# Every fourth B product of a selective scan made by GpSimd in SBUF

**Profiler page.** How to read it: one execution, slowest core, us unless ns; L and a number is a source line. 1 busy time by engine, 2 the same in 40 slices (tenths; PEclk the granted TensorE clock), 3 DMA queues, 4 the chain that set the end, 5 groups by cost and what they waited for, 6 DMA issues and landing times. The chain is left out here.

```text
span 5031.4 us, 51782 instructions
## 1 busy us (share of the span) xinstructions
PE 4006.5 (80%) x17598; PEld 2183.0 (43%) x17598; DVE 3423.3 (68%) x3696; ACT 1874.1 (37%) x2761; POOL 2043.8 (41%) x1173
## 2 busy tenths in 40 slices
PE   5577766787577757768986999999968968889968
PEld 3233333333233323325553666666644535555522
DVE  6799878997899779973552323232354977777756
ACT  4444353445444544432332222222245742222235
POOL 4377646774577547752552000000064643333300
PEclk9799988999899979999887999999989988998879
DMA  4045524553255214554655545454364221221221
GB/s 148 19 157 163 158 75 133 161 163 112 89 166 164 71 46 154 163 171 130 224 188 217 175 164 175 164 175 164 127 223 148 77 103 48 67 66 57 67 73 66
DMA packets 283722, 655.65 MB, mean 130 GB/s; under 512 B 33619, under 2 KB 162051, under 8 KB 279875
## 3 DMA queue, kind: packets, MB, share of 16 engines
q1 hardware_dynamic: 262514, 573.73, 35.1%
q0 software_dynamic: 16128, 66.07, 3.7%
q10 hardware_dynamic: 4944, 14.22, 0.7%
HBM read 500.34 MB, written 153.58 MB: 130 GB/s over the span
## 5 line engine op out<-in xcount | busy, mean ns | idle before, releaser
L781 POOL TENSOR_TENSOR c_hc<-c_h,c_cb 128x768 f32<-128x768 f32 x576 | 1042.7, 1811 | 448.4 <-DVE c_h L762 434.3
L689 PE MATMUL c_py<-c_hc,ss2d_ident 128*128 128x512 f32 (+1 forms) x2304 | 893.1, 510 | 315.0 <-POOL c_hc L781 314.5
L689 PEld LDWEIGHTS c_py<-c_hc,ss2d_ident 128*128 128x128 f32 x2304 | 395.2, 190 | 793.7 <-POOL c_hc L781 508.3
L762 DVE TENSOR_TENSOR_SCAN c_h<-c_a,c_carry,c_pb 128x768 f32<-128x768 f32 x384 | 691.4, 1801 | 0.0
L709 ACT ACTIVATE c_a<-ss2d_dt,ss2d_aneg 128x768 f32<-128x768 f32 x576 | 537.0, 933 | 315.5 <-DVE c_h L762 284.4
L754 DVE TENSOR_TENSOR c_pb<-c_pb,ss2d_du 128x768 f32<-128x768 f32 x576 | 542.0, 942 | 37.7 <-PE c_pb L675 36.8
L1320 PE MATMUL m_ph<-m_xt,m_wt 128*128 128x384 f16 x2916 | 493.1, 327 | 1.9 <-DMA m_wt<-wsp 1.6
L1606 POOL DMA_INDIRECT g_ye<-yd,l_yat x72 | 77.9, 1082 | 1023.2 <-DVEq L1522 1003.0
L1334 PE MATMUL m_py<-m_wt,m_hh 128*128 128x384 f16 x1944 | 478.3, 326 | 0.0
L1368 ACT ACTIVATE m_act_out<-m_ph,m_b 128x384 f32<-128x384 f32 x324 | 170.2, 577 | 713.0 <-PE m_ph L1320 713.0
L1320 PEld LDWEIGHTS m_ph<-m_xt,m_wt 128*128 128x128 f16 x2916 | 282.2, 98 | 182.5 <-issue 4.1
(11 more groups left out here) (322 smaller groups left out, 7006.0 us busy)
## 6 DMA issues: line engine op xcount, KB each, us to landing
c_cb<-cd SPq DMA_DIRECT2D x384, 384.0 KB, 3.5
m_wt<-wsp SPq DMA_DIRECT2D x54, 2304.0 KB, 8.7
c_cb<-cd SPq DMA_DIRECT2D x384, 192.0 KB, 3.4
xs<-a_zero SPq DMA_DIRECT2D x51, 576.0 KB, 7.3
o_wc<-in_wm POOLq DMA_DIRECT2D x24, 768.0 KB, 8.1
wsp<-o_ws POOLq DMA_DIRECT2D x24, 768.0 KB, 5.1
xbc<-v_out SPq DMA_DIRECT2D x14, 1152.0 KB, 4.6
m_xg<-xs SPq DMA_DIRECT2D x27, 576.0 KB, 8.1
```

What stands on the lines that cost most here:

```text
L689: ins = nc.tensor.matmul(py[:, top:end], ident[:, :], hc[m % ABUFS][:, top:end], start=False, stop=n == NS - 1)
L762: nc.vector.tensor_tensor_scan(h[m % HBUFS][:, :], a[m % ABUFS][:, :], pb[m % BBUFS][:, 0:SEG], carry[:, n:n + 1] if seg else 0.0, ALU.mul ...
L781: nc.gpsimd.tensor_tensor(hc[m % ABUFS][:, :], h[m % HBUFS][:, :], cb[m % HBUFS][:, :], ALU.mult).then_inc(weighed, 1)
```

**Old kernel.**

| of the kernel before | |
|---|---|
| median of three runs | 5039.79 us |
| the profiled execution | 5034.22 us, span 5031.4 us |
| VectorE busy in the span | 3423.3 us (68%) |
| GpSimd busy in the span | 2043.8 us (41%) |
| TensorE busy in the span | 4006.5 us (80%) |
| one scan stage and its edges, 241 to 642 us (401 us): VectorE, GpSimd, TensorE busy | 380.65, 275.81, 311.23 us |

**Computes.**

```python
def step(h, inp):
    u_t, dt_t, B_t, C_t = inp
    h = h * jnp.exp(dt_t[..., None] * A) + (dt_t * u_t)[..., None] * B_t[:, :, None, :]
    y_t = jnp.einsum('bkdn,bkn->bkd', h, C_t)
    return (h, y_t)
```

**Change tried.** Of every four steps, the last takes its B product from GpSimd: a DMA repeats the row of B over 128 partitions of an SBUF tile, and GpSimd multiplies the tile by `du` in place, four steps ahead. TensorE spreads no row for that step and VectorE makes no product. Its scan reads the decay and the product from SBUF; all decays stay in two SBUF buffers. For this the projection stage stores the rows of B as well as those of C. GpSimd's product with C is written over the row of C, of which there are now six buffers, and the sums of y run three steps behind the scan where it was one.

```diff
-                sp.dma_start(cd.rearrange("b n l -> n b l")[:, :, cols(q)], xd[q % 2][NS:BC, :, :]).then_inc(c_out[q % 2], 16)
+                sp.dma_start(cd.rearrange("b n l -> n b l")[:, :, cols(q)], xd[q % 2][0:BC, :, :]).then_inc(c_out[q % 2], 16)
...
-ABUFS, BBUFS, HBUFS = 2, 3, 4
+ABUFS, BBUFS, HBUFS, CBUFS, POOL_EVERY, LAG = 2, 3, 4, 6, 4, 3
...
+        def by_pool(m):
+            return m % POOL_EVERY == POOL_EVERY - 1
...
+            def b_row(m):
+                turn = pool_turn(m)
+                if turn >= 2:
+                    sp.wait_ge(scanned, m - 2 * POOL_EVERY + 1)
+                repeat(bb[turn % 2], place(m)[2], m, bb_in[turn % 2])
...
+                if m >= CBUFS:
+                    sp.wait_ge(summed, m - CBUFS + 1)
+                repeat(cb[m % CBUFS], NS + n, m, c_in[m % CBUFS])
+                if by_pool(m) and m + POOL_EVERY < STEPS:
+                    b_row(m + POOL_EVERY)
...
-                if m + 2 < STEPS:
+                if m + 2 < STEPS and not by_pool(m + 2):
                     spread(m + 2)
-                if m:
-                    gather(m - 1)
-            gather(STEPS - 1)
+                if m >= LAG:
+                    gather(m - LAG)
+            for m in range(STEPS - LAG, STEPS):
+                gather(m)
...
             def scan(m):
                 _, seg, n = place(m)
-                dve.wait_ge(fed, m + 1)
+                if by_pool(m):
+                    dve.wait_ge(pool_fed, pool_turn(m) + 1)
+                    source = bb[pool_turn(m) % 2][:, :]
+                else:
+                    dve.wait_ge(fed, dve_turn(m) + 1)
+                    source = pb[m % BBUFS][:, 0:SEG]
...
-                nc.vector.tensor_tensor_scan(h[m % HBUFS][:, :], a[m % ABUFS][:, :], pb[m % BBUFS][:, 0:SEG],
+                nc.vector.tensor_tensor_scan(h[m % HBUFS][:, :], rate(m), source,
                                              carry[:, n:n + 1] if seg else 0.0, ALU.mult, ALU.add).then_inc(scanned, 1)
...
             for m in range(STEPS):
-                if m + 1 < STEPS:
+                if m + 1 < STEPS and not by_pool(m + 1):
                     feed(m + 1)
                 scan(m)
...
+            def feed(m):
+                turn = pool_turn(m)
+                b_arrived[turn % 2] += 16 if place(m)[0] < 2 else 32
+                pool.wait_ge(bb_in[turn % 2], b_arrived[turn % 2])
+                nc.gpsimd.tensor_tensor(bb[turn % 2][:, :], bb[turn % 2][:, :], cols(du, m), ALU.mult).then_inc(pool_fed, 1)
+
+            feed(POOL_EVERY - 1)
             for m in range(STEPS):
                 ct, seg, n = place(m)
...
+                if by_pool(m) and m + POOL_EVERY < STEPS:
+                    feed(m + POOL_EVERY)
...
-                if m >= ABUFS:
-                    pool.wait_ge(summed, m - ABUFS + 1)
                 pool.wait_ge(scanned, m + 1)
-                nc.gpsimd.tensor_tensor(hc[m % ABUFS][:, :], h[m % HBUFS][:, :], cb[m % HBUFS][:, :], ALU.mult).then_inc(weighed, 1)
+                nc.gpsimd.tensor_tensor(cb[m % CBUFS][:, :], h[m % HBUFS][:, :], cb[m % CBUFS][:, :], ALU.mult).then_inc(weighed, 1)
```

More of the change, by code:

```diff
@@ L605, in ss2d_scan @@
     with Stage(nc, f"c{k}") as s:
-        a, hc = ([s.sb(f"{x}{v}", [P, SEG]) for v in range(ABUFS)] for x in ("a", "hc"))
-        h, cb = ([s.sb(f"{x}{v}", [P, SEG]) for v in range(HBUFS)] for x in ("h", "cb"))
+        a, bb = ([s.sb(f"{x}{v}", [P, SEG]) for v in range(2)] for x in ("a", "bb"))
+        h = [s.sb(f"h{v}", [P, SEG]) for v in range(HBUFS)]
+        cb = [s.sb(f"cb{v}", [P, SEG]) for v in range(CBUFS)]
         carry = s.sb("carry", [P, NS])
@@ L610, in ss2d_scan @@
         py = s.ps("py", [P, 2 * BANK])
-        c_in = [s.sem(f"c_in{v}") for v in range(HBUFS)]
+        c_in = [s.sem(f"c_in{v}") for v in range(CBUFS)]
+        bb_in = [s.sem(f"bb_in{v}") for v in range(2)]
         win, wh, wl, taps, bias, alog = parts
         win_in, w_hi = s.sem("win_in"), s.sem("w_hi")
-        b_ready, fed, a_ready, scanned, weighed, summed, whole, kept, ordered = (s.sem(x) for x in (
-            "b_ready fed a_ready scanned weighed summed whole kept ordered".split()))
+        b_ready, fed, pool_fed, a_ready, scanned, weighed, summed, kept, ordered = (s.sem(x) for x in (
+            "b_ready fed pool_fed a_ready scanned weighed summed kept ordered".split()))
         block = s.block()
@@ L622, in place, with pool_turn, dve_turn, rate @@
             return m // (SEGS * NS), m // NS % SEGS, m % NS
+        def by_pool(m):
+            return m % POOL_EVERY == POOL_EVERY - 1
+        def pool_turn(m):
+            return m // POOL_EVERY
+        def dve_turn(m):
+            return m - (m + 1) // POOL_EVERY
+        def rate(m):
+            return a[m % ABUFS][:, :]
         def cols(t, m):
@@ L646, in _, with repeat @@
         def _(sp):
+            def repeat(tile, row, m, signal):
+                ct, seg, _ = place(m)
+                for top, end, b in ((0, P, ct),) if ct < 2 else ((0, REST, 0), (REST, P, 1)):
+                    sp.dma_start(tile[top:end, :], cd[b, row:row + 1, seg * SEG:(seg + 1) * SEG].to_broadcast([end - top, SEG])
+                                 ).then_inc(signal, 16)
+            def b_row(m):
[3 more added lines that the diff above has]
+                repeat(bb[turn % 2], place(m)[2], m, bb_in[turn % 2])
+            b_row(POOL_EVERY - 1)
             for m in range(STEPS):
                 ct, seg, n = place(m)
[L649 to L654, removed]
+                if m >= CBUFS:
[3 more added lines that the diff above has]
+                    b_row(m + POOL_EVERY)
                 if m in (SEGS * NS + NS, 2 * SEGS * NS + NS):
@@ L688, in gather @@
                 for top, end in PIECES:
-                    ins = nc.tensor.matmul(py[:, top:end], ident[:, :], hc[m % ABUFS][:, top:end], start=False, stop=n == NS - 1)
+                    ins = nc.tensor.matmul(py[:, top:end], ident[:, :], cb[m % CBUFS][:, top:end], start=False, stop=n == NS - 1)
                 ins.then_inc(summed, 1)
@@ L708, in decay @@
                     keep(m - ABUFS)
-                nc.scalar.activation(a[m % ABUFS][:, :], cols(dt, m), ACT.Exp, scale=aneg[:, ct, n:n + 1]).then_inc(a_ready, 1)
+                nc.scalar.activation(rate(m), cols(dt, m), ACT.Exp, scale=aneg[:, ct, n:n + 1]).then_inc(a_ready, 1)
             def keep(m):
@@ L729, in _ @@
                 decay(m)
-                if n == 2 and m > NS:
+                if n == 4 and m > NS:
                     evict(m // NS - 1)
@@ L752, in feed @@
             def feed(m):
-                dve.wait_ge(b_ready, m + 1)
+                dve.wait_ge(b_ready, dve_turn(m) + 1)
                 nc.vector.tensor_tensor(pb[m % BBUFS][:, 0:SEG], pb[m % BBUFS][:, 0:SEG], cols(du, m), ALU.mult).then_inc(fed, 1)
@@ L772, in _ @@
         def _(pool):
-            arrived = [0] * HBUFS
+            arrived, b_arrived = [0] * CBUFS, [0] * 2
+            def feed(m):
[4 more added lines that the diff above has]
+            feed(POOL_EVERY - 1)
             for m in range(STEPS):
                 ct, seg, n = place(m)
-                arrived[m % HBUFS] += 16 if ct < 2 else 32
-                pool.wait_ge(c_in[m % HBUFS], arrived[m % HBUFS])
-                if m >= ABUFS:
-                    pool.wait_ge(summed, m - ABUFS + 1)
+                if by_pool(m) and m + POOL_EVERY < STEPS:
+                    feed(m + POOL_EVERY)
+                arrived[m % CBUFS] += 16 if ct < 2 else 32
+                pool.wait_ge(c_in[m % CBUFS], arrived[m % CBUFS])
                 pool.wait_ge(scanned, m + 1)
-                nc.gpsimd.tensor_tensor(hc[m % ABUFS][:, :], h[m % HBUFS][:, :], cb[m % HBUFS][:, :], ALU.mult).then_inc(weighed, 1)
+                nc.gpsimd.tensor_tensor(cb[m % CBUFS][:, :], h[m % HBUFS][:, :], cb[m % CBUFS][:, :], ALU.mult).then_inc(weighed, 1)
                 if m == FETCH + 14 and after is not None:
@@ L2458, in program @@
     xs, wsp, yd = dram("xs", ROOM, 2 * D, dt=F16), dram("wsp", CHUNKS, P, 2, HID, dt=F16), dram("yd", EG * G, D)
-    ss2d(nc, c, w, x, y, xs, dram("cd", IMAGES, NS, L))
+    ss2d(nc, c, w, x, y, xs, dram("cd", IMAGES, BC, L))
     sz, dt_raw, xbc, x3 = dram("sz", T, DIN), dram("dt_raw", P, NT, HEADS), dram("xbc", CT, P, T), dram("x3", T, D)
```

**Effect.** The edit cost 0.53% of the run time.

The changed kernel takes 5068.83 us (median of five runs, 5054.81 to 5072.28), against 5039.79 us before: a ratio of 1.0053, with a 95% interval of 1.0039 to 1.0067. It is slower by 29 us, where 88 us had been forecast.

The account below looks back on a forecast made before the run. GpSimd was to set the pace: five products, 9.06 us, plus 1.72 us lost to the scan, about 10.9 with gaps, 0.6 over 10.28 us; 144 times, about 90 us lost on 5040. Forecast 5128 us, range 5055 to 5190.

Parts of the forecast that it names:

- VectorE bounds the stage, and a product taken from it is worth 0.85 us: Scan stages: VectorE is slowest at 10.28 us per four steps; one product less makes it 9.43 us.
- the case without turns: Scan stages, four steps: VectorE 9.43 us, GpSimd 9.06 us; VectorE would still bound and 122 us would go.
- the other side: The kernel gets faster, 5040 - 122 = 4918 us; chance of faster 0.23.
- the slow scan: Every fourth step's scan reads slowly enough that GpSimd runs beside it; strongest way to 4918 us.
- Lag, buffers and store are off the path, and TensorE gets less work: The sums' lag of three, six C buffers and larger row store are off the path; TensorE's work shrinks; no size given.
- The scan takes turns with GpSimd, as a subtraction in the projection stage did: Every fourth scan, with two SBUF inputs, excludes GpSimd, like a subtraction that took 3.25 us instead of 0.95.
- GpSimd then needs about 10.9 us for four steps and sets the pace: Scan stages: GpSimd's 9.06 + 1.72 = 10.78 us, about 10.9 with gaps, replaces 10.28; about 90 us lost.
- the time lost to the scan: Every fourth step: GpSimd loses the whole scan, 1.72 us, besides its five products.
- an allowance for gaps: A few hundredths of a microsecond between GpSimd's instructions, taking four steps from 10.78 to about 10.9 us, an estimate.
- VectorE's wait, up to 1.81 us: Ahead of every fourth step's scan VectorE stands waiting up to 1.81 us, while GpSimd sets the pace.

**Why the forecast had the direction and missed the size.**

The main cause of the outcome is shown: the scan that reads both long operands from SBUF and GpSimd's products take turns. In the changed kernel, where the stage repeats itself, that scan took 2.87 us and GpSimd's product behind it 3.27 us. With nothing altered but the place of the decay, PSUM instead of SBUF, both took 1.81 to 1.82 us, and the kernel took 4913.86 us instead of 5068.83. The turns thus cost 155 us, and a change that would have won 127 lost 29.

That the scan is slow by itself once both operands lie in SBUF is ruled out by the changed kernel's own trace. Where such a scan came up just as GpSimd's product ended, 0.15 us before 1698.83, it took 1.79 us (start us, us, engine, line):

```profile
1697.01 1.82 POOL L822 TENSOR_TENSOR c_cb<-c_h,c_cb 128x768 f32<-128x768 f32 x1
...
1698.68 1.79 DVE L795 TENSOR_TENSOR_SCAN c_h<-c_a,c_carry,c_bb 128x768 f32<-128x768 f32 x1
```

The Trainium skill says in "SBUF — State Buffer" (Who interferes with whom) that a VectorE instruction with two SBUF inputs contends with a GpSimd instruction that reads SBUF, and that the port pair they share is an exclusive lock. The trace agrees for this scan: where it took 2.87 us it ended 1.62 us after GpSimd's product did, and GpSimd's next product was longer by 1.46 us.

Point by point:

- *VectorE bounds the stage, and a product taken from it is worth 0.85 us.* Right. With the decay in PSUM four steps took 9.42 us, where the forecast had 9.43 for the case without turns. The time that the forecast gave for the other side, 4918 us, is within 5 us of what that kernel took, though by another way than the slow scan that the forecast had named for it.
- *Lag, buffers and store are off the path, and TensorE gets less work.* Right. With lag, buffers and store kept and no product of B made by GpSimd, the kernel took 5036.05 us against 5041.0 before (a ratio of 0.9984 to 1.0003). TensorE's smaller work was not tested by itself.
- *The scan takes turns with GpSimd, as a subtraction in the projection stage did.* Right, for the reason given: the scan waited 1.06 us and GpSimd 1.45 us in the stretch where four steps took 10.47 us.
- *GpSimd then needs about 10.9 us for four steps and sets the pace, 0.6 us more than 10.28, which makes about 90 us.* This step failed, in its size and in who sets the pace. It took GpSimd's product at the recorded 1.81 us, the time lost to the scan at 1.72 us, and added an allowance for gaps. From start to start a product took 1.77 us, as each record overlaps the next, so no gap was to be added; and GpSimd lost 1.45 us to the scan (it began its next product after 3.22 us). Together 5 x 1.77 + 1.45 = 10.30 us, and 0.02 us x 144 = 3 us would have been lost. Four steps take just that where GpSimd runs without a gap, as here from 1499.53 to 1509.83 (x4 are four products in one line):

```profile
1499.53 8.57 POOL L822 TENSOR_TENSOR c_cb<-c_h,c_cb 128x768 f32<-128x768 f32 x4
...
1503.81 2.67 DVE L795 TENSOR_TENSOR_SCAN c_h<-c_a,c_carry,c_bb 128x768 f32<-128x768 f32 x1
...
1508.06 1.80 POOL L812 TENSOR_TENSOR c_bb<-c_bb,ss2d_du 128x768 f32<-128x768 f32 x1
...
1509.83 8.58 POOL L822 TENSOR_TENSOR c_cb<-c_h,c_cb 128x768 f32<-128x768 f32 x4
...
1514.10 2.69 DVE L795 TENSOR_TENSOR_SCAN c_h<-c_a,c_carry,c_bb 128x768 f32<-128x768 f32 x1
```

  In the stretch from 1108.06 to 1118.53 four steps took 10.47 us, and there GpSimd is not the slower one: from 1116.05 to 1116.20 it stands idle, until the scan that began at 1114.26 has ended.
- *VectorE's wait, up to 1.81 us, only follows from GpSimd's pace.* That was left at a bound and should have been a term of its own. VectorE's own sum is 9.43 us and the wait 2.87 - 1.81 = 1.06 us: 10.49 us, where 10.47 was measured. With the multiplication of the B row by GpSimd left out, GpSimd had about 1.8 us less to do in four steps and stood idle for 468.9 us ahead of its products with C, yet four steps took 10.48 us and the kernel 5071.41 us. So the wait alone suffices for this pace.

Both paces occur in the changed kernel, and a stage loses by the one it runs at. Of the scans from SBUF that continue an earlier segment, the median was 2.86 us in the first and the fourth stage, which grew by 5.9 and 5.4 us from first scan to last, and 2.69 and 2.68 us in the second and third, which grew by 2.7 and 1.0 us.

The outcome was also hard to size because it is a small difference of large sums: 122 us saved, 129.6 us of longer scans. VectorE's sum at every step would give 0.21 us x 144 = 30 us, near the 29 measured, but in part by luck: the four stages grew by 15.0 us from first scan to last, and the rest lies between and behind them.

What stays open is why a stage runs at one pace or the other, and why 8.1 us more lie between the stages (519.2 instead of 511.1). With the decay in PSUM it was 512.5 us there, and without GpSimd's multiplication of the B row, where the scans wait as long as in the change, 513.3 us; so the turns alone don't account for the 8.1 us. Each of these figures is from one execution.

**What to carry to other kernels.**

Before work moves from VectorE to GpSimd, count for every VectorE instruction that will run beside GpSimd how many of its long operands lie in SBUF afterwards. Here the product that moved left PSUM for SBUF, and that made the scan which reads it the costly one; one operand in PSUM, here the decay in a buffer that the step left free, turned a loss of 0.5% into a gain of 2.45%. And where two engines take turns, work out both sums, each engine's work from start to start plus what it waits for the other, since unloading the one that looks full may give nothing: with a fifth of GpSimd's products left out the kernel took 5071.41 us, where the whole change took 5068.83.

**What had not been expected of the hardware.**

- The turns cost as much with GpSimd busy for 263.42 of 374.90 us of a stage (its multiplication of the B row left out) as with it busy for 369.68 of 373.70 us (the whole change): a scan of 2.87 us and four steps of 10.48 and 10.47 us. The stage of the kernel with less work on GpSimd reads (us; the busy time of TensorE, of its weight loads, of VectorE, ScalarE and GpSimd, each with its count; TensorE's granted clock, DMA share, GB/s)

```profile
785.80:1160.70 374.90, 279.76 (x886) 130.94 (x886) 372.86 (x251) 160.18 (x251) 263.42 (x144) 0.92 0.63 197
```

  What counts is how much of a GpSimd product is left when the scan comes up: with 1.25 us left it took 2.87 us, with 0.15 us left 1.79 us. The order of the steps sees to the former: the scan comes up one VectorE product, 0.85 us, behind the scan ahead of it, while GpSimd is at that one's product with C (read from the timeline; no other order was tried).
- ScalarE wrote the decay into PSUM in 901 ns, and into SBUF in 933 ns, so the better place for the scan cost ScalarE nothing.
- The Trainium skill says in "Perfetto Trace Analysis" (Optimizing Scalar/DVE Operations) that moving operations between VectorE and GpSimd might not help, since they share an SBUF read port. Here the same move lost 0.5% with both operands of the scan in SBUF, and won 2.45% with one of them in PSUM.
